# Cross-attention and a quantised FFN on one core: the weights' exponents spread over five pairs, their rounding on GpSimd, the opening in another order

### What is the reference?

```
x = x + xattn(layernorm(x), ctx)          # 16 sequences of 128 tokens, 256 channels, 16 heads of 16
x = x + ffn(layernorm(x))                 # 256 -> 1024 -> 256

ffn:  h = einsum(block_quant(x), block_quant(w_fc)) + b_fc
      h = gelu(h)
      y = einsum(block_quant(h), block_quant(w_proj)) + b_proj

block_quant(v, m_bits=3, bk=32): per block of 32 elements
      e = floor(log2(max|v|));  scale = exp2(e - 3);  q = round(v / scale) * scale
```

### Which lines change?

It has three parts.

- **Weights.** DVE keeps `amax`, `exp` and `mag` of a quarter (`weight_exponents`), one quarter at a time at eight places given by `EXPONENTS_AT`: after window 3 of pair 0, windows 0, 1 and 3 of pair 1, windows 1 and 3 of pair 2, window 3 of pairs 3 and 4. GpSimd does the add as well as the subtraction (`round_weights`), for quarters 0 to 6 in pairs 1 to 4 and for the last one in pair 5.
- **Opening.** GpSimd's memsets of `QS` and `bpart` move behind the first `xn`; of `V1` only the half that stays one is filled. TensorE starts with 40 multiplications of `ones_b` by itself. K's and Q's weights are transposed before x, and K is projected before V's weights are transposed. Three of the four DMAs that restack Q of pair 0 are issued from ScalarE's queue, and DVE makes `QC` of pair 0.
- **FFN.** In tile 0 `quantise_rest`, and in tiles 3 and 7 `quantise` and `quantise_rest`, stand ahead of `hrn` of that tile instead of behind it.

```diff
-                    sp.dma_start(to[par][32 * g:32 * g + HD, :], full[t][:, g * P:(g + 1) * P])\
-                      .then_inc(arrived, 16)
+                    if p or t == 0 or g == NG - 1:
+                        sp.dma_start(to[par][32 * g:32 * g + HD, :], full[t][:, g * P:(g + 1) * P])\
+                          .then_inc(arrived, 16)
...
             def stack_values(p, par):
...
-            sp.wait_ge(sm["ones_set"], 5)
+            sp.wait_ge(sm["qs_set"], 2)
...
+            sp.wait_ge(sm["ones_set"], 3)
...
-            copy_tc(0)
-            for n in range(3):
-                if n == 1:
-                    copy_tx(0)
+            def copy_wT(n):
...
+            copy_tc(0)
+            copy_wT(0)
+            copy_wT(1)
+            copy_tx(0)
...
+            copy_wT(2)
...
+            act.wait_ge(sm["proj_copied"], 2)
+            act.wait_ge(sm["qs_set"], 1)
+            for g in range(NG - 1):
+                act.dma_start(QS[0][32 * g:32 * g + HD, :], full[1][:, g * P:(g + 1) * P]).then_inc(sm["q_stacked"], 16)
...
-            nc.gpsimd.memset(bpart[:, :], 0.0).then_inc(sm["ones_set"], 1)
-            for n in range(2):
-                nc.gpsimd.memset(QS[n][:, :], 0.0).then_inc(sm["ones_set"], 1)
...
             def power1(p):
...
+            pool.wait_ge(sm["xn_ready"], 2)
...
-                nc.gpsimd.memset(V1[n][:, :, :, :, :], 1.0).then_inc(sm["v1_set"], 1)
+                nc.gpsimd.memset(QS[n][:, :], 0.0).then_inc(sm["qs_set"], 1)
+            nc.gpsimd.memset(bpart[:, :], 0.0).then_inc(sm["ones_set"], 1)
+            for n in range(2):
+                nc.gpsimd.memset(V1[n][:, :, :, :, HD:2 * HD], 1.0).then_inc(sm["v1_set"], 1)
...
             def queries_apart(p, par):
...
-            queries_apart(0, 0)
...
-                if 2 <= i < 6:
-                    round_off(2 * i - 4)
+                if 1 <= i < 5:
+                    round_weights(2 * i - 2)
...
-                if 2 <= i < 6:
-                    round_off(2 * i - 3)
+                if 1 <= i < 4:
+                    round_weights(2 * i - 1)
+                if i == 5:
+                    round_weights(7)
...
-            def round_off(u):
+            def round_weights(u):
...
+                flat = blocks(rows[:, :, :].rearrange("p a e -> p (a e)")[:, some])
+                mag = spread(w_mag[n][:, q * nb:(q + 1) * nb], nb)
+                pool.wait_ge(sm["w_mag_done"], u + 1)
+                nc.gpsimd.tensor_tensor(flat, flat, mag, ALU.add).then_inc(sm["w_round"], 1)
...
-                nc.gpsimd.tensor_tensor(blocks(dst[:, :, :].rearrange("p a e -> p (a e)")[:, some]),
-                                        blocks(rows[:, :, :].rearrange("p a e -> p (a e)")[:, some]),
-                                        spread(w_mag[n][:, q * nb:(q + 1) * nb], nb), ALU.subtract)\
-                    .then_inc(sm["fc_ready"], 1)
+                nc.gpsimd.tensor_tensor(blocks(dst[:, :, :].rearrange("p a e -> p (a e)")[:, some]), flat, mag,
+                                        ALU.subtract).then_inc(sm["fc_ready"], 1)
...
+            dve.wait_ge(sm["q_stacked"], 16 * NG)
+            V.tensor_copy(QC[0][:, :, :].rearrange("p n (j w) -> p n j w", j=NJ // KC),
+                          QS[0][:, :].rearrange("p (j n w) -> p n j w", j=NJ // KC, n=2 * NM)).then_inc(sm["q_apart"], 1)
...
             def maxes(k):
...
-            def round_weights(n, q):
...
-                rows, arrived = ((fc_rows, sm["fc_in"]), (pj_rows, sm["pj_in"]))[n]
-                dve.wait_ge(arrived, 16)
-                u = 4 * n + q
+            def weight_part(u):
...
+                n, q = divmod(u, 4)
...
-                flat = rows[:, :, :].rearrange("p a e -> p (a e)")[:, q * nb * BLK:(q + 1) * nb * BLK]
-                mag = w_mag[n][:, q * nb:(q + 1) * nb]
+                rows = (fc_rows, pj_rows)[n][:, :, :].rearrange("p a e -> p (a e)")
+                return n, rows[:, q * nb * BLK:(q + 1) * nb * BLK], w_mag[n][:, q * nb:(q + 1) * nb], nb
...
+            def weight_exponents(u):
+                n, flat, mag, nb = weight_part(u)
+                dve.wait_ge(sm[("fc_in", "pj_in")[n]], 16)
...
-                dve.wait_ge(sm["w_mag_done"], u + 1)
-                V.tensor_tensor(blocks(flat), blocks(flat), spread(mag, nb), ALU.add)\
-                    .then_inc(sm["w_round"], 1)
...
+            EXPONENTS_AT = {(0, 3): 0, (1, 0): 1, (1, 1): 2, (1, 3): 3, (2, 1): 4, (2, 3): 5, (3, 3): 6, (4, 3): 7}
...
+            def weights_at(i, w):
...
+                if (i, w) in EXPONENTS_AT:
+                    weight_exponents(EXPONENTS_AT[i, w])
...
             def step(i, par, first, last):
...
+                weights_at(i, 0)
...
                 maxes(k + 2)
...
+                weights_at(i, 1)
...
                 maxes(k + 4)
...
-                if i < 2:
-                    round_weights(i, 0)
-                    round_weights(i, 1)
+                weights_at(i, 2)
...
                 if last:
...
-                if i < 2:
-                    round_weights(i, 2)
-                    round_weights(i, 3)
+                weights_at(i, 3)
                 if last:
...
+                if t == 0:
+                    quantise_rest(NPAIR - 3)
+                if t in (3, LAST_OUT + 2):
+                    quantise(NPAIR - 2 + t // LAST_OUT)
+                    quantise_rest(NPAIR - 2 + t // LAST_OUT)
...
-                if t == 0:
-                    quantise_rest(NPAIR - 3)
-                if t == 3:
-                    quantise(NPAIR - 2)
-                    quantise_rest(NPAIR - 2)
...
-                if t == LAST_OUT + 2:
-                    quantise(NPAIR - 1)
-                    quantise_rest(NPAIR - 1)
...
-            pe.wait_ge(sm["perm_set"], 1)
-            trans_c(0, 0)
-            for n in range(3):
+            def trans_w(n):
...
-                if n == 0:
-                    trans_x(0)
-            for t in range(3):
...
+            pe.wait_ge(sm["ones_set"], 2)
+            for n in range(40):
+                ins = T.matmul(bank[3][:, 0:P], ones_b[:, :], ones_b[:, :], start=True, stop=True)
+            ins.then_inc(sm["warm"], 1)
+            pe.wait_ge(sm["perm_set"], 1)
+            trans_c(0, 0)
+            trans_w(0)
+            trans_w(1)
+            trans_x(0)
+            pe.wait_ge(sm["wT_out"], 1)
+            project(0, 0)
+            trans_w(2)
+            for t in range(1, 3):
...
-            pe.wait_ge(sm["ones_set"], 8)
+            pe.wait_ge(sm["ones_set"], 6)
...
             def trans_q(t):
```

2 lines of the change are left out of this document (1 added, 1 removed).

### Where does the old version spend its time?

One profiled execution on the slowest core, in us unless ns is written; L12 is line 12 of the kernel. 1 busy time (PEld: TensorE's weight loads), 2 busy tenths in 40 slices (PEclk: granted clock), 3 DMA queues, 4 the chain that ended last, 5 costly groups with the idle time before them and its releaser, 6 DMA issues.

```text
span 282.9 us, 6219 instructions
## 1 busy us (share of the span) xinstructions
PE 232.1 (82%) x2216; PEld 172.4 (61%) x2224; DVE 208.4 (74%) x438; ACT 174.7 (62%) x463; POOL 115.4 (41%) x114
## 2 busy tenths in 40 slices
PE   2776995986788998998999999989869749649963
PEld 1655773675467777777777777767527527426742
DVE  6721379569936778878878878587698999999970
ACT  2342664574456777767767767798735725637972
POOL 7301002002520380580580570451625653658893
PEclk9997799899669999999999999999977978988998
DMA  7482782043104325225215314313031000101111
GB/s 212 112 259 60 230 208 51 27 89 81 56 2 96 74 59 101 70 66 97 68 30 93 75 27 88 75 25 62 0 53 23 19 22 19 37 20 39 37 58 56
DMA packets 37662, 20.35 MB, mean 72 GB/s; under 512 B 12788, under 2 KB 37376, under 8 KB 37632
## 3 DMA queue, kind: packets, MB, share of 16 engines
q1 hardware_dynamic: 34992, 17.33, 26.4%
q10 hardware_dynamic: 2640, 2.62, 3.0%
HBM read 7.35 MB, written 2.10 MB: 33 GB/s over the span
## 4 chain that ended last, share of the span: by engine, by line
PE 57%; DVE 27%; issue 9%; ACT 2%; SPq 1%; POOL 1%; DMA 1%; POOLq 0%; DVEq 0%; ACTq 0%
PE bank L933 14%; PE bank L986 8%; PE s_banks L974 7%; DVE probT L723 6%; PE bank L1028 5%; PE s_banks L968 5%; PE s_banks L1135 3%; PE bank L1009 3%; PE bank L1167 3%; DVE h_amax L865 3%; DVE hrn L877 3%; DVE negm L715 2%; PE s_banks L1133 2%; DVE xn L767 2%; DVE w_amax L796 2%
## 5 line engine op out<-in xcount | busy, mean ns | idle before, releaser
L384 ACT ACTIVATE prob<-s_banks,negm 128x128 f32<-128x128 f32 x256 | 72.9, 368 | 47.9 <-DVE negm L715 46.2
L715 DVE TENSOR_REDUCE negm<-s_banks 128x4 f32<-128x512 f32 x64 | 43.8, 685 | 38.0 <-PE s_banks L974 38.0
L986 PE MATMUL bank<-ident_f,prob 128*128 128x128 f32 x256 | 42.2, 289 | 14.5 <-DVE probT L723 14.5
L723 DVE COPY probT<-bank 128x512 f32<-128x512 f32 x64 | 43.9, 685 | 9.4 <-PE bank L986 9.4
L986 PEld LDWEIGHTS bank<-ident_f,prob 128*128 128x128 f32 x256 | 28.1, 144 | 23.9 <-issue 20.4
L621 POOL TENSOR_TENSOR hq<-hrn,h_mag 128x1024 bf16<-128x1024 f32 x16 | 30.8, 1924 | 24.4 <-DVE hrn L877 24.4
L933 PE MATMUL bank<-cT,wT 128*128 128x256 f32 x128 | 34.4, 417 | 0.0
L470 ACT ACTIVATE s_banks<-s_banks 128x512 f32<-128x512 f32 x32 | 17.9, 580 | 20.8 <-PE s_banks L1135 20.5
L521 POOL TENSOR_TENSOR rs<-ve,neg_half 128x2 f32<-128x2 f32 x8 | 5.6, 696 | 56.6 <-DVE ve L671 56.3
L933 PEld LDWEIGHTS bank<-cT,wT 128*128 128x128 f32 x128 | 26.2, 215 | 3.6
L530 POOL TENSOR_TENSOR XQ<-xr,x_mag 128x512 bf16<-128x512 f32 x8 | 8.4, 1048 | 45.7 <-DVE xr L785 45.7
(11 more groups left out here) (111 smaller groups left out, 417.4 us busy)
## 6 DMA issues: line engine op xcount, KB each, us to landing
oden<-oT SPq DMA_DIRECT2D x64, 64.0 KB, 2.4
KS<-full SPq DMA_DIRECT2D x32, 64.0 KB, 2.3
QS<-full SPq DMA_DIRECT2D x32, 64.0 KB, 2.3
VS<-full SPq DMA_DIRECT2D x64, 32.0 KB, 2.0
out<-full SPq DMA_DIRECT2D x16, 128.0 KB, 1.7
X<-in_x ACTq DMA_DIRECT2D x1, 1536.0 KB, 7.6
cbuf<-in_ctx SPq DMA_DIRECT2D x6, 256.0 KB, 3.0
fc_rows<-in_L_ffn_w_fc SPq DMA_DIRECT2D x1, 1024.0 KB, 5.9
```

Source lines behind the costliest of these rows:

```text
L384: ins = nc.scalar.activation(prob[:, k % 4, u, s, :], s_banks[:, 2 * (k % 2) + u, s * P:(s + 1) * P], ACT.Exp, bias=negm[:, k % 4, u, s:s ...
L715: V.tensor_reduce(negm[:, k % 4, :, :], s_banks[:, 2 * (k % 2):2 * (k % 2) + 2, 0:2 * P].rearrange("p u (s t) -> p u s t", s=2), axis=AX.X ...
L723: V.tensor_copy(probT[:, k % 4, :, :, :].rearrange("p u s t -> p (u s t)"), pt_bank(k)[:, :])\
L986: ins = T.transpose(pt_bank(k)[:, (2 * u + s) * P:(2 * u + s + 1) * P], prob[:, k % 4, u, s, :], ident_f[:, :])
```

### What were the times without the change?

| | |
|---|---|
| median of three runs | 286.91 us |
| the profiled execution | 284.65 us |
| its span | 282.9 us |
| PE busy | 232.1 us (82%) |
| DVE busy | 208.4 us (74%) |
| ACT busy | 174.7 us (62%) |
| POOL busy | 115.4 us (41%) |
| chain that ended last, by engine | PE 57%, DVE 27%, issue 9%, ACT 2% |

### Faster or slower?

Faster: a run takes 5.9% less time than it did.

The change makes the kernel faster: 271.21 us (median of four runs, 267.18 to 274.25) against 286.14 us (four runs), a ratio of 0.941 with a 95% interval of 0.927 to 0.955. The forecast was 270. The profiled execution of the change took 271.36 us, 13.3 less than the one of before (284.65). It lies 1.6% above the fastest run of its kernel, so the medians carry the verdicts, and the profile is used for where the time went.

A forecast was written before the change was run, and what follows sets the result against it. Bound: a chain of waits alternating between TensorE and VectorE, lengthened by clumped weight work. Terms -16.7 (to pair 2's window 1), +0.8 and -1.2 gave -17.1; with +1.5 for clock, -15.6: forecast 270 us, 267.5 to 273.

The forecast's parts named there:

- The weights: Pairs 0 to 2: window 3 of pairs 0 and 1 -2.4 each, window 0 of pair 1 -2.2, of pair 2 -5.9.
- the rival that the restacking of queries sets pairs 1 and 2: Pairs 1 and 2: restacking, not VectorE, sets their length; only opening and FFN gains remain, 279 to 280 us; chance 0.06.
- GpSimd's side: Eight adds arriving on GpSimd, 1.1 us each, delay pairs 3 to 5: together +0.8, bounds 0 and +2.
- the slower rival: Pairs 1, 2, 3, 5: GpSimd becomes the bound; slower from about 3.5 us an add, 293 us at 4; chance 0.03.
- The opening: Up to the first scores: they start at 19.8 instead of 23.87, -4.1 us, bounds -1.5 and -5.2.
- The clock term: K's projection in the opening: -1.2 if the 40 multiplications bring TensorE to its upper clock, 0 if not.
- the term for V's transposes: Opening: V's transposes no longer stand ahead of K's projection, -0.8 us.
- The term for the two queues: Opening: Q's four DMA issues go out on two queues instead of behind K's four, -1 us.
- the first rival: TensorE at half clock in the opening (+1.7) and at pair 1's start (+3): 273 to 276 us; chance 0.2.
- The second rival: Pair 1's queries not held up by the loads: pair 1 starts 2.5 earlier, 266 us; chance 0.13.
- The FFN: Tile 0 +1.0, tiles 3 and 7 -1.1 each: together -1.2 us, bounds +1 and -3.
- The +1.0 of tile 0: FFN tile 0: rounding operations ahead of `hrn` delay TensorE and the residual of tile 2 by 1.0 us.

The follow-up runs named there:

- nw_pjlate: The changed kernel without the 40 multiplications and with the second FFN matrix's load issued behind pair 2's context: 268.11 us, ratio 0.937 to the kernel before.
- b_weights: The kernel before with the weights part of the change alone, opening and FFN as before: 272.17 us, ratio 0.954.
- b_ffn: The kernel before with the FFN part of the change alone (tiles 0, 3 and 7): 283.06 us, ratio 0.989.

### Why was the prediction right, and where its terms were not?

**The weights: right.** The clumps went as said. Window 3 of pair 1 took 4.53 (4.5 said), window 0 of pair 2 5.67 (5.68 said), `w_mag` 0.17 to 0.18 everywhere. The other two, window 3 of pair 0 and window 0 of pair 1, are hidden in the change behind pair 1's queries (8.13 and 8.79); in `nw_pjlate`, where nothing waits for these, they took 4.54 and 5.67, with 4.5 and 5.68 said. The mechanism is shown by `b_weights` (-13.4 alone), and the rival that the restacking of queries sets pairs 1 and 2 is refuted by it: those pairs fell to 20.12 and 20.82. What the prediction did not separate is that 11 of it come from spreading the clumps and only 2 to 3 from the move to GpSimd.

**GpSimd's side: right in size.** +0.8 was said, +0.76 came. Over half of it is at the place named, pair 3 into 4: the next scores 0.26 late behind the copy (0 to 0.1 said), and 0.18 more in the window behind it (0.3 said). The rest is around pair 5, whose window 0 took 5.92 instead of 5.67. Pair 3 into 4 (timelines of POOL and DVE in the change):

```profile
106.07 1.05 POOL L611 TENSOR_TENSOR pj_rows<-pj_rows,w_mag 128x512 f32<-128x512 f32 x1
107.20 1.05 POOL L613 TENSOR_TENSOR pj_q<-pj_rows,w_mag 128x512 bf16<-128x512 f32 x1
108.19 1.19 POOL L553 COPY QC<-QS 128x1024 f32<-128x1024 f32 x1
...
108.08 1.45 DVE L689 TENSOR_SCALAR xn<-X,mv,rs 128x256 f32<-128x256 f32 x2
```

The add took 1.05 (1.1 taken), far from the 3.5 from which the slower rival would have decided. The rule of the Trainium skill (GPSIMD Engine Reference, section 3.1) gave 1.35 an add and +1.6; on this shape the ratio to DVE's 0.69 is 1.5, not 1.96, and the measurement decides.

**The opening: the mechanism half right, the size off.** Said -4.1, came -1.85 (single profiles on one opening scatter by 0.6 here). The two `xn` did fall from 2.21 to 0.74, and the cast from 2.42 to 0.23, so that `xn` ended at 6.79 instead of 9.08. But in the new order the transposes of Q's weights stand ahead of those of x, and TensorE waited there for a load (timeline of PE in the change):

```profile
8.88 1.12 PE L956 MATMUL s_banks<-ident_f,w_rows 128*128 128x128 f32 x4 [0.84 <-DMA w_rows<-in_L_xattn_Wq]
```

K's projection started at 10.64 instead of 11.76, 1.1 earlier, where the terms for `xn` and for V's transposes had 2.3. The clock term failed: K's projection took 3.45 where 1.89 was taken, and before it every group of transposes ran at half rate (1.06 to 1.12 for four). And the term for V's transposes was counted on the wrong product: they left K's way, but stand now (13.93) between K's projection and Q's, and it is Q that the first scores wait for. Q's projection started at 14.36 instead of 14.65. The term for the two queues held: Q's first issue is 1.25 earlier, of which the projection gave 0.3 (timelines of ACT and DVE in the change):

```profile
10.89 0.37 ACTq L372 DMA_DIRECT2D X<-in_x  x1
...
17.22 2.05 ACTq L381 DMA_DIRECT2D QS<-full  x3
19.32 1.14 ACT L334 ACTIVATE full<-bank,bias 128x128 f32<-128x128 f32 x4 [2.13 <-issue]
...
21.18 0.69 DVE L723 COPY QC<-QS 128x1024 f32<-128x1024 f32 x1 [2.03 <-DMA QS<-full]
```

They went out at 17.22 (18.47 before), behind the slow projection. The three issues also held ScalarE for 2.13 us, so V was copied late, its restacking started at 20.48 (21.00 before), and the FFN loads at 30.02 (30.28 before). This is the step that failed most. The prediction had the loads 3.5 earlier, and with them pair 1's queries at 40.0. It counted what Q's DMAs gain by leaving SyncE's queue and not what they hold up on ScalarE's.

**Pair 1's start: the right wait, with the wrong time.** "Pair 1's scores right after a copy of queries that waited for its DMA" is what the trace shows, at 44.34 instead of 41.1. The term for windows 0 to 2 of pair 0 was too large (14.19 us, not 16.51: TensorE did not fall to half clock behind its wait of 3.16 us), and that gain was lost in the same wait, as was the opening's. The allowance of 1.5 for a stretch at half clock came out as 8.79 - 5.68 = 3.1. Both halves of the first rival thus came about (half clock in the opening, and again at pair 1 after a wait for its queries), though its 273 to 276 did not, for other terms made up for them. The second rival, that the loads do not hold pair 1 up, is refuted by the profiles with one load moved. Two of the prediction's own signs of being wrong came: a first score after 21.5 (22.02) with K's projection at 3.06 or more (3.45), and pair 1 over 22 (23.24; pair 2 took 20.82). Together pair 2's window 1 came at 73.25, 10.3 earlier than before, where -16.7 + 1.5 had been said.

**The FFN: too small by 2.6, and in part by luck of the clock.** Said -1.2, came -3.76. The `xn` of tiles 3 and 7 took 1.37 instead of 2.32, and from `h_amax` of tile 3 to that of tile 4 went 5.94 instead of 7.01, -1.07 each as said. Missing in the sum was what TensorE did after these waits. Before (timeline of PE, tile 10), then after (PE, tile 5):

```profile
253.00 0.59 PE L1133 MATMUL s_banks<-bpart,ones_b 65*128 65x512 bf16 x1 [3.80 <-DVE hrn L877]
```

```profile
216.89 0.38 PE L1157 MATMUL s_banks<-bpart,ones_b 65*128 65x512 bf16 x1 [2.82 <-DVE hrn L900]
```

The same multiplication took 0.59 after a wait of 3.80 and 0.38 after one of 2.82. In this profile TensorE was at the upper clock after both of the shorter waits, and that is 0.7 us more each: 34.21 - 31.37 = 2.84 from the residual of tile 2 to `h_amax` of tile 8, of which 2.14 are the two waits, and 0.74 behind tile 8 (32.44, then 31.70). The 2.14 is the edit's and repeats: `h_amax` of tile 3 to that of tile 4 takes 5.93 or 5.94 in all ten profiles with the new places of tiles 3 and 7, and 7.01 or 7.02 in the four with the old. The clock's part does not always come. The first stretch took 31.36 or 31.37 in eight of the ten but 32.05 and 32.06 in two; behind tile 8 five took 31.61 to 31.70 and five, `b_ffn` among them, 32.19 to 32.39, hardly less than before.

The +1.0 of tile 0 is real (0.9 at a like clock, above) but did not show here (9.43 against 9.60), since TensorE took 5.82 from the up projection of tile 2 to that of tile 3 and 6.88 before. The sign of the part is confirmed by `b_ffn` (-2.5 in the median, -1.7 in its profile, in which tile 0 cost 1.2); at a like clock it is 0.9 - 2.14 = -1.2, as said, and the other 2.5 are TensorE's clock in this one profile.

**So the total came near by two errors that partly cancel.** The stretch up to pair 2 gave 4.9 less than was said (10.3 for 15.2), the FFN 2.6 more; -15.6 was forecast from the profiled execution, and -13.3 came. That 270 lies so close to 271.21 is luck to that extent. The sign and the range rested on the weights, and these are shown.

### What carries over to other kernels?

Spread work that stands in clumps between two waits of the bounding chain before thinking of moving it to another engine: here that was 11 of 13 us. When something ahead of a transfer is made faster, look at what the next transfer waits behind; a large load that nobody needs yet belongs behind the small copies that the next scores wait for (here the copy of the queries then came 9.5 to 10.9 us after the first load instead of 12.5 to 14.4; the medians differ by 4.7, which their intervals do not settle). When work is put in another order, follow each product to the operation that waits for it: what leaves the way of K may stand in the way of Q. And cost every wait of TensorE twice: by its length, and by what the clock may do behind it, which no single profile settles.
